# Latent attention: unrounded f32 weights stationary, values and ones moving, in place of rounded halves

## What was changed

The exponential is taken once, in f32, into four buffers (PR). Its 128 x 128 blocks are TensorE's stationary operand, as plain f32, and V with its column of ones, as plain f32 too, is the moving one: four products a step, each of 65 columns, whose output has queries on partitions. All four query tiles accumulate side by side in bank 6, so the bank is first set to zero by a bf16 product of a row of zeros (264 columns), and the products that follow accumulate. VectorE divides straight out of bank 6, and TensorE waits for that before the next zeros. Gone are the splitting of V on GpSimd, the low parts, the copy of the sums and their turning.

```diff
@@ buffers
-    QK2, VL = k.sb_twice(("QK2", [P, N1 - TB // 2, 2 * H0, E0], F32), ("VL", [P, (N1 - TB // 2) * 2 * D], F32R), ctx)
-    VL = VL[:, 0:NK * H0 * (E0 + 2)].rearrange("p (k h e) -> p k h e", k=NK, h=H0)
-
-    V, VH = k.sb_twice(("V", [P, NK, H0, E0 + 2], F32), ("VH", [P, NK, H0, E0 + 2], F32R), ctx)
+    QK2 = sb("QK2", [P, N1 - TB // 2, 2 * H0, E0])
+    V = sb("V", [P, NK, H0, E0 + 2])
...
-    PH = sb("PH", [P, 4, CH], F32R)
-    PR = G[:].rearrange("p u h e -> p u (h e)")
-    PL = [x[:, i].rearrange("p h a e -> p (h a e)") for x in (QAs, KAs) for i in range(2)]
-    OU = sb("OU", [P, 2, 512])
+    PR = sb("PR", [P, 4, CH])
+    zb = sb("zb", [1, TC * 66], BF16)
...
-    def low_part(eng, b, m):
-        n = b * NB + m
-        eng.wait_ge(s["ex"], n + 1)
-        if m >= 4:
-            eng.wait_ge(s["av"], n - 3)
-        r = C if m % NK == 0 else P
-        eng.tensor_tensor(PL[m % 4][0:r, :], PR[0:r, m % 2, :], f32(PH[0:r, m % 4, :]), ALU.subtract)\
-            .then_inc(s[low_made(b, m)[0]], 1)
...
@@ gpsimd
-            link(pool.memset(f32(VH[:, :, :, E0:E0 + 1]), 1.0))
-            link = Link(pool, s["pool"])
+            link(pool.memset(V[:, :, :, E0:E0 + 1], 1.0))
+            link(pool.memset(zb[:], 0.0))
...
-                for i, (r, kt) in enumerate(((C, slice(0, 1)), (P, slice(1, NK)))):
-                    v, vh, vl = (x[0:r, kt, :, 0:E0].rearrange("p k h e -> p (k h) e") for x in (V, VH, VL))
-                    one = k.ones[0:r, 0:1].unsqueeze(2).broadcast_to([r, (1 if i == 0 else TB) * H0, E0])
-                    pool.tensor_tensor(vl, v, one, ALU.mult).then_inc(link.sem, 1)
-                    link.n += 1
-                    if i == 0:
-                        pool.memset(f32(VL[:, :, :, E0:E0 + 1]), 0.0).then_inc(link.sem, 1)
-                        link.n += 1
-                    pool.wait_ge(link.sem, link.base + link.n)
-                    link(pool.tensor_tensor(vl, v, f32(vl), ALU.subtract))
-                    link(pool.tensor_tensor(vh, v, one, ALU.mult))
-                pool.sem_inc(s["vs"], 1)
...
-                for m in range(NB):
-                    if low_made(0, m)[0] == "pl":
-                        low_part(pool, b, m)
...
@@ vector
                 def norm_out(h, q):
                     n = b * H0 * nq + h * nq + q
-                    dve.wait_ge(s["oturned"], n + 1)
-                    ov = bank[7][:, 0:TC * 66].rearrange("p (t e) -> p t e", e=66)
+                    dve.wait_ge(s["av"], (n + 1) * NK)
+                    ov = bank[6][:, 0:TC * 66].rearrange("p (t e) -> p t e", e=66)
                     link(dve.reciprocal(rden[:, q, :].unsqueeze(2), ov[:, :, E0:E0 + 1]))
                     dve.tensor_tensor(O[:, q * TC:(q + 1) * TC, h * E0:(h + 1) * E0], ov[:, :, 0:E0],
                                       rden[:, q, :].unsqueeze(2).broadcast_to([P, TC, E0]), ALU.mult)\
...
-                        if h > 0 and t == TB - 1:
+                        if h > 0 and t == TC + 1:
                             norm_out(h - 1, 0)
-                        if h > 1 and t == TC - 1:
+                        if h > 1 and t == 0:
                             norm_out(h - 2, 1)
 
-                for m in range(NB - NU + 1, NB, 2):
-                    low_part(dve, b, m)
-                    if m - (NB - NU) == LAG:
-                        norm_out(H0 - 2, 1)
-                    if m - (NB - NU) == NK + LAG - 1:
-                        norm_out(H0 - 1, 0)
+                norm_out(H0 - 2, 1)
+                norm_out(H0 - 1, 0)
                 norm_out(H0 - 1, 1)
...
@@ scalar
-                for m in range(NB + LAG):
+                for m in range(NB):
                     n = b * NB + m
                     h, u = divmod(m, NU)
                     if m < NB:
                         act.wait_ge(s["sc"], n + 1)
-                        if m >= 2:
-                            made, count = low_made(b, m - 2)
-                            act.wait_ge(s[made], count)
                         if m >= 4:
                             act.wait_ge(s["av"], n - 3)
                         r = C if u % NK == 0 else P
                         bias = {"bias": mcur[0:C, :]} if u % NK == 0 else {}
-                        act.activation(PR[0:r, m % 2, :], bank[4 + m % 2][0:r, :], ACT.Exp, **bias)
-                        act.activation(PH[0:r, m % 4, :], bank[4 + m % 2][0:r, :], ACT.Exp, **bias).then_inc(s["ex"], 1)
+                        act.activation(PR[0:r, m % 4, :], bank[4 + m % 2][0:r, :], ACT.Exp, **bias).then_inc(s["ex"], 1)
                         if h + 1 < H0 and u in (NU // 2 + 1, NU - 1):
                             max_rows(h + 1, 0 if u < NU - 1 else 1)
-                    if m >= LAG and (m - LAG) % NK == NK - 1:
-                        q = (m - LAG) // NK % nq
-                        act.wait_ge(s["av"], n - LAG + 1)
-                        act.activation(OU[0:E0 + 1, q, :], bank[6][0:E0 + 1, :], ACT.Copy).then_inc(s["ou"], 1)
...
@@ tensor
                     kt = u % NK
-                    made, count = low_made(b, m)
-                    pe.wait_ge(s[made], count)
-                    if m == 0:
-                        pe.wait_ge(s["vs"], b + 1)
-                    elif kt == 0:
-                        pe.wait_ge(s["ou"], b * H0 * nq + m // NK)
+                    pe.wait_ge(s["ex"], n + 1)
+                    if kt == 0:
+                        if m:
+                            pe.wait_ge(s["on"], b * H0 * nq + m // NK)
+                        pe.matmul(bank[6][:, 0:TC * 66], zb[:, 0:P], zb[:], start=True, stop=False)
                     r = C if kt == 0 else P
-                    high, low = PH[0:r, m % 4, :], PL[m % 4][0:r, :]
-                    for i, (v, w) in enumerate(((VH, high), (VL, high), (VH, low))):
-                        mm = pe.matmul(bank[6][0:E0 + 1, :], v[0:r, kt, h, 0:E0 + 1], w,
-                                       start=kt == 0 and i == 0, stop=kt == NK - 1 and i == 2)
+                    for t in range(TC):
+                        mm = pe.matmul(bank[6][:, t * 66:t * 66 + E0 + 1], PR[0:r, m % 4, t * P:(t + 1) * P],
+                                       V[0:r, kt, h, 0:E0 + 1], start=False, stop=kt == NK - 1 and t == TC - 1)
                     mm.then_inc(s["av"], 1)
 
-                def turn_out(h, q):
-                    n = b * H0 * nq + h * nq + q
-                    pe.wait_ge(s["ou"], n + 1)
-                    if h or q:
-                        pe.wait_ge(s["on"], n)
-                    for t in range(TC):
-                        i = pe.transpose(bank[7][:, t * 66:t * 66 + E0 + 1], OU[0:E0 + 1, q, t * P:(t + 1) * P],
-                                         k.ident[0:E0 + 1, 0:E0 + 1])
-                    i.then_inc(s["oturned"], 1)
-
-                pe.wait_ge(s["init"], 3)
+                pe.wait_ge(s["init"], 4)
                 for t in range(TB):
                     coarse(0, t)
                 shift_rows(0, 0)
                 shift_rows(0, 1)
-                for m in range(NB + LAG + 2):
+                for m in range(NB + LAG):
                     n = b * NB + m
                     h, u = divmod(m, NU)
                     q, kt = divmod(u, NK)
                             shift_rows(h + 1, 0)
                         if u == NU - 1:
                             shift_rows(h + 1, 1)
-                    if m >= LAG + 2 and (m - LAG - 2) % NK == NK - 1:
-                        turn_out(*divmod((m - LAG - 2) // NK, nq))
```

More of the change, by code:

```diff
@@ L353, in latent_attention @@
     names = ("z turned lnF split proj kept sq rnr rn G GF stacked kturned qturned kst qst "
-             "mm mneg bturned bst sc ex pl plv vs av ou oturned on o2turned otf osplit yo xadd dve pool bo init").split()
+             "mm mneg bturned bst sc ex av on o2turned otf osplit yo xadd dve pool bo init").split()
     s = {n: k.sem(f"a_{n}") for n in names}
@@ L394, in _ @@
             link(pool.memset(f32(KB[E0:E0 + 1, :, :]), 1.0))
-            link(pool.memset(f32(VH[:, :, :, E0:E0 + 1]), 1.0))
-            link = Link(pool, s["pool"])
+            link(pool.memset(V[:, :, :, E0:E0 + 1], 1.0))
+            link(pool.memset(zb[:], 0.0))
             with pool.Fori(0, B) as b:
-                link.turn(b * 7)
                 for j in range(N1):
@@ L412, in _ @@
                             .then_inc(s["GF"], 1)
-                pool.wait_ge(s["kept"], (b + 1) * N1)
-                pool.wait_ge(s["GF"], (b + 1) * N1)
-                for i, (r, kt) in enumerate(((C, slice(0, 1)), (P, slice(1, NK)))):
-                    v, vh, vl = (x[0:r, kt, :, 0:E0].rearrange("p k h e -> p (k h) e") for x in (V, VH, VL))
-                    one = k.ones[0:r, 0:1].unsqueeze(2).broadcast_to([r, (1 if i == 0 else TB) * H0, E0])
-                    pool.tensor_tensor(vl, v, one, ALU.mult).then_inc(link.sem, 1)
-                    link.n += 1
-                    if i == 0:
```

(6 more changed lines are left out.)

## The computation

```python
ln = layernorm(latents, ln_l_g, ln_l_b)          # latents: layernorm(x), 1024 rows
q = ln @ Wq.T
kv = concatenate([xn @ Wkv.T, ln @ Wlkv.T], axis=1)   # 77 + 1024 rows
qn = rmsnorm(q, qn_g) * SCALE
kn = rmsnorm(k, kn_g)
attn = einsum('bhid,bhjd->bhij', qn, kn)
attn = where(full_mask, attn, -finfo.max)
attn = softmax(attn, axis=-1)
out = einsum('bhij,bhjd->bhid', attn, v)
return out @ Wo.T + bo
```

## The kernel as it stood

| | |
|---|---|
| median of three runs | 2919.86 us (2918.8 to 2932.57) |
| profiled execution, own time | 2937.41 us |
| its span | 2935.6 us, mean granted clock 0.914 |
| TensorE busy | 2575.4 us (88%) |
| TensorE weight loads | 2094.3 us (71%) |
| VectorE, ScalarE, GpSimd busy | 1532.7, 1430.3, 688.9 us |

### One profiled run, no edit

One profiled execution on the slowest core, in us unless ns is written; L12 is line 12 of the kernel. 1 busy time (PEld: TensorE's weight loads), 2 busy tenths in 40 slices (PEclk: granted clock), 3 DMA queues, 4 the chain that ended last, 5 costly groups with the idle time before them and its releaser, 6 DMA issues.

```text
span 2935.6 us, 40739 instructions
## 1 busy us (share of the span) xinstructions
PE 2575.4 (88%) x14436; PEld 2094.3 (71%) x14436; DVE 1532.7 (52%) x3000; ACT 1430.3 (49%) x2464; POOL 688.9 (23%) x524
## 2 busy tenths in 40 slices
PE   3697897896975655888799999999999999999999
PEld 3565565665653344566488899999999999999998
DVE  5745646646559956666455444444334433443333
ACT  3474574574654622334366544444444444444443
POOL 4673673755740032543100000000000000000000
PEclk7698697797896966899899999999999999999999
DMA  2000000000010000000200000000000000000000
GB/s 84 0 1 2 1 1 2 1 1 2 1 30 0 0 16 3 1 2 1 58 12 12 8 15 12 12 15 12 12 11 15 12 11 12 15 11 5 8 22 30
DMA packets 44209, 34.54 MB, mean 12 GB/s; under 512 B 18608, under 2 KB 39524, under 8 KB 43876
## 3 DMA queue, kind: packets, MB, share of 16 engines
q1 hardware_dynamic: 44004, 31.87, 3.8%
HBM read 27.33 MB, written 4.19 MB: 11 GB/s over the span
## 4 chain that ended last, share of the span: by engine, by line
PE 50%; DMA 0%; SPq 0%; DVE 0%; ACT 0%; issue 0%; DVEq 0%
PE psum L1919 25%; PE psum L1904 24%; PE psum L1881 0%; DMA b<-in_L_ffn_b_dram 0%; PE psum L825 0%; PE psum L1889 0%; DVE X L1759 0%; SPq L1645 0%; DVE zT_lo L1701 0%; ACT zT_hi L1816 0%; ACT GT L1822 0%; SPq L1653 0%; SPq L1652 0%; SPq L1656 0%; SPq L1658 0%
## 5 line engine op out<-in xcount | busy, mean ns | idle before, releaser
L1740 DVE TENSOR_TENSOR hS_lo<-hF,hS_hi 128x512 fp32r<-128x512 f32 x512 | 354.5, 692 | 827.9 <-ACT hS_hi L1846 824.6
L1843 ACT ACTIVATE hF<-psum,b 128x512 f32<-128x512 f32 x512 | 353.3, 690 | 732.7 <-PE psum L1904 732.6
L1919 PE MATMUL psum<-W_hi,hS_lo 128*128 128x256 f32 x2048 | 579.1, 283 | 0.0
L1919 PE MATMUL psum<-W_lo,hS_hi 128*128 128x256 f32 x2048 | 578.8, 283 | 0.0
L1919 PE MATMUL psum<-W_hi,hS_hi 128*128 128x256 f32 x2048 | 578.7, 283 | 0.0
L1919 PEld LDWEIGHTS psum<-W_hi,hS_hi 128*128 128x128 f32 x2048 | 390.0, 190 | 28.1 <-issue 7.4
L1919 PEld LDWEIGHTS psum<-W_lo,hS_hi 128*128 128x128 f32 x2048 | 390.2, 191 | 18.0
L1919 PEld LDWEIGHTS psum<-W_hi,hS_lo 128*128 128x128 f32 x2048 | 390.3, 191 | 0.0
L1846 ACT ACTIVATE hS_hi<-psum,b 128x512 fp32r<-128x512 f32 x512 | 349.5, 683 | 0.0
L1904 PE MATMUL psum<-zT_hi,W_hi 128*128 128x512 f32 x1024 | 325.1, 399 | 2.7 <-DVE zT_lo L1701 2.7
L1904 PE MATMUL psum<-zT_lo,W_hi 128*128 128x512 f32 x1024 | 320.0, 393 | 0.0
(11 more groups left out here) (329 smaller groups left out, 4188.5 us busy)
## 6 DMA issues: line engine op xcount, KB each, us to landing
rawe<-in_L_ffn_W_dram SPq DMA_DIRECT2D x64, 256.0 KB, 2.7
X<-in_x_dram SPq DMA_DIRECT2D x4, 1024.0 KB, 11.2
out_dram<-X SPq DMA_DIRECT2D x8, 512.0 KB, 2.9
b<-in_L_ffn_b_dram SPq DMA_DIRECT2D x1, 1024.0 KB, 7.7
H<-in_L_ffn_w_down_dram SPq DMA_DIRECT2D x1, 704.0 KB, 6.9
H<-in_L_ffn_w_gate_dram SPq DMA_DIRECT2D x1, 640.0 KB, 4.5
H<-in_L_ffn_w_up_dram SPq DMA_DIRECT2D x1, 640.0 KB, 5.7
rWl<-in_L_xattn_Wlkv_dram SPq DMA_DIRECT2D x1, 512.0 KB
```

The source lines that it names most:

```text
L1740: dve.tensor_tensor(hS["lo"][:, m % NH, :], hF[:, m % 2, :], f32(hS["hi"][:, m % NH, :]), ALU.subtract).then_inc(s["hs"], 1)
L1843: act.activation(hF[:, m % 2, :], bank[4 + m % 2][:], ACT.Gelu_apprx_tanh, bias=bias)
L1919: i = pe.matmul(bank[t][:, 0:D], hS[x][:, m % NH, t * P:(t + 1) * P], w2(y, e % 2, f), start=f == 0 and j == 0, stop=f == F1 - 1 and j == 2)
```

## Timing with the edit

The kernel now needs 8.4% more time.

The changed kernel takes 3206.67 us in the median of four runs (3161.69 to 3258.78) against 2920.76 us (2918.80 to 2932.57); the ratio is 1.084, 95% interval 1.0805 to 1.0878. The ratio rests on the two shorter runs, 3161.69 and 3178.41 us; their mean granted clocks are 0.862 and 0.857, those of the other two (3234.93 and 3258.78 us) 0.839 and 0.832, so the spread, too, goes with the clock. The profiled execution has a span of 3160.0 us, 224.4 more than before.

What follows compares the result with a forecast made beforehand. TensorE was taken as the limit of the weighing stage: +61 us for unrounded products, +17 added, -64 given back, sum +14, rounded up to +20 us; predicted 2940 us, range 2835 to 3205.

Steps and rivals of the forecast that it cites:

- likeliest case: Weighing stage: weights loaded twice for an unrounded product, +0.21 us a step, +61 us in all; kernel predicted at 2940 us.
- four weight loads a product: Value products: weights loaded four times a product, which would cost 0.43 us, the kernel ending near 3190 us.
- the full clock taken for granted: Weighing stage: TensorE's costs were counted at a granted clock of 1.00, with no term for a lower one.
- The price of an unrounded product: Value products: two loads of about 0.11 us each, four products about 0.86 us, +0.21 us a step.
- The rivals with one load and with four: Value products: one load, about 0.13 us a product, kernel about 2840 us; four loads, 0.43 us, near 3190 us.
- The savings: Given back, 64 us: copied-sums waits 16, low-parts waits about 20, GpSimd's splitting of V 13, transposes 10, shorter tail 5.
- the zeros: Seeds of the bank on TensorE before the value products accumulate: 5 us added.
- the transposes: Transposes of the sums on TensorE, dropped by the change: 10 us given back.
- the copied sums: TensorE's waits for the copied sums: 16 us given back.
- the low parts: TensorE's waits for the low parts made on GpSimd: about 20 us given back.
- the division: Waits of TensorE for the division out of the same bank: 12 us added.
- GpSimd no longer splitting V: Beside the splitting a VectorE subtraction takes 3.77 instead of about 0.5 us: 13 us given back in four batches.

## Looking back

### Why the prediction's range held and its likeliest case did not

The change was forecast to make the kernel slower, 2940 us with a range of 2835 to 3205. It is slower, 3161.69 and 3178.41 us in the runs that the ratio rests on, near the upper end of the range, and 3206.67 us, just above it, in the median of all four. The direction was right. That the range held is luck: its upper end stood for a price of four weight loads a product, and what came was another cost, the clock. The likeliest case missed by more than 220 us.

**Main cause, shown: the granted clock.** In the stages of steps the kernel before ran at 1.00 and took 423.8 us; the changed one ran at 0.77, 0.77, 0.54 and 0.77 and took 641.1. At full clock the changed stage takes 114.0 us (measured with the sums of successive halves in two banks in turn), plus 1.4 us of hand-over waits (147.00 less 145.59 busy), so 115.4 and 462 for four. So about 180 of the 217 us are the clock, and about 38 the work. With a 512-column product added to 51 steps of a stage, 204 in all, every stage ran at 1.00 and the kernel took 3024 us, with more work, against 3207.

**The step that failed: the full clock taken for granted.** The forecast's sum has no term for a lower clock; the runs showed about 180 us in its place. Three long products of a step, 1536 columns, were replaced by four short ones of 65 that are bound by their weight loads, so TensorE is occupied without a gap and streams far fewer columns. That alone left three of four stages at 1.00 when the hand-over waits were gone, and all four runs of that kernel (2976.32 to 3073.89 us) are shorter than every run of the changed one. The waits alone don't do it either: the kernel before waited 20 times for its copied sums, up to 1.1 us, and none of its stages lost the clock. With both, few columns and waits of 0.47 us for the division in the same bank, the clock fell in all four stages, each time within 2 us after a wait, and it came back in none before the stage was over. Six more such waits passed without a fall.

Two fillers of the same length, with the same short hand-over wait, separate further: one product of 512 columns a step kept 1.00 in four stages of four, two products of 32 columns in none. Unrounded f32 isn't needed for the fall: with rounded weights and values the clock was 0.54 to 0.67. But columns alone don't sort these runs. That rounded step streams 1288 columns in 0.90 us, the unrounded one with the 512-column filler 1796 in 1.59, and it was the first whose clock fell, with hand-over waits of 0.91 us against 0.24. What decides at which wait the clock falls, and whether a stage starts at 1.00 (in one profiled execution none did), stays open.

The Trainium skill, "TensorE: Matmul & The Clock Gate", Why this matters for your kernels, advises to keep TensorE continuously busy for the full clock; here TensorE was occupied for 221.80 of 221.80 us at 0.50, so by these records busy time isn't enough, and the measurement decides. Its section A second HAM failure mode: psum-queue depth-cycling has short idle spots between groups of products as a cause of a swinging clock; the falls after 0.47 us waits agree, though here the clock didn't swing back before the stage was over.

**The price of an unrounded product: right.** From a 78-column product after which the next one came late, a load of 128 columns was put at 0.11 us, two loads a product, four products at 0.86 us and a step at +0.21. Measured at full clock: 0.10 a load, two loads, 0.81 us, a step from 1.17 to 1.36, +0.19. The rivals with one load and with four are out: the records show two. With rounded operands, one load each, the four products took 0.36 us.

**The savings: forecast at 64 us, about half came.** The whole sum at full clock was forecast at +14 to +20 us. It is +38 in the stages and about +7 outside them (224.4 less 217.3), 45 in all; the one run with two banks at a mean clock of 0.92 took 2976 us, 45 over the kernel before beside it. The busy time of TensorE in the four stages grew by 50 us (405.6 to 4 x 114.0), where 56 were forecast: 61 for the steps and 5 for the zeros, less 10 for the transposes. The waits are the first miss. The forecast took off 36 us, 16 for the copied sums and 20 for the low parts, and added 12 for the division. But TensorE's products stood idle for 18.2 us in all in the four stages before, 16 of them for the copied sums; where it waited for low parts, its products lost only 1.2 us, and the rest were waits of its weight loads behind products that were still running. The division costs 5.6 us at full clock, so the waits gave back 13 us and not 24. The second miss is outside the stages, where 13 us were forecast for GpSimd no longer splitting V and 5 for a shorter tail. The slow subtraction did shrink from 3.77 to 0.42 us, but GpSimd's eight additions to x moved forward and a VectorE cast beside them took 6.30 us in place of 1.40. The stretch ahead of each stage became about 3 us longer, 12 us in four batches, and what follows the last stage 5 us shorter.

**ScalarE and GpSimd: right.** Half the exponentials gone and GpSimd idle in the stages gave no time of their own: ScalarE only waited longer for TensorE's scores, 404 us in place of 73.

### What to carry to other kernels

Replacing long moving operands by stationary ones trades streamed columns for weight loads. Before counting the saving at the present clock, ask whether the stream that is left still holds it, and work out the stage at 0.50 too: here 114 us became 212. Waits of half a microsecond can cost the rest of a stage at half clock in a thin stream, where the dense one before passed waits of up to 1.1 us unharmed, so give the accumulators a second bank first. Count a wait as a gain only where TensorE's products stand idle, not where only its weight loads wait. Where an engine is relieved, see what it does earlier, and beside whom.

### What the runs showed of the hardware that was not expected

- The clock of a stage has two lasting outcomes for the same instructions: 114.0 and 212.2 us, in neighbouring batches of one execution.
- More TensorE work made the kernel faster, 3024.28 us against 3206.67 in the medians; as much TensorE time in short products made it slower, 3390.78.
- A weight load of 128 columns took nearly twice as long at half the clock: the four unrounded products of a step, bound by their eight loads, take 0.81 us at 1.00 and 1.56 at 0.50.
- A cast on VectorE, begun while GpSimd ran, took 6.30 us in place of 1.40 and ended 0.3 us after the last of nine GpSimd instructions in a row, not after the first.
